# Mixing matmuls that stream both parts of a complex weight, and spectra joined after the load

### What does this kernel compute?

```
B, CI, CO, H, W = (16, 32, 32, 128, 128); M1, M2 = (32, 32)
def _L0_conv_ref(x, w1_re, w1_im, w2_re, w2_im):
    w1 = w1_re + 1j * w1_im
    w2 = w2_re + 1j * w2_im
    x_ft = jnp.fft.rfft2(x, axes=(-2, -1))
    top = jnp.einsum('bixy,ioxy->boxy', x_ft[:, :, :M1, :M2], w1)
    bot = jnp.einsum('bixy,ioxy->boxy', x_ft[:, :, -M1:, :M2], w2)
    out_ft = zeros(B, CO, H, W // 2 + 1) with top and bot in their corners
    return jnp.fft.irfft2(out_ft, s=(H, W))
def _L1_conv_ref(x, ...):
    q  = 3x3 depthwise of a 1x1 convolution of x
    kv = 7x7 depthwise of a 1x1 convolution of x;  k, v = halves of kv
    out = ifft2(fft2(8x8 patches of q) * fft2(8x8 patches of k)).real
    out = layernorm over channels(out) * ln_w + ln_b
    return 1x1 convolution of (out * v) + proj_b
x = x + _L0_conv_ref(_gn(x), ...)      # _gn: each channel of an image by its mean and variance
x = x + _L1_conv_ref(_gn(x), ...)
```

### Which lines change?

Each mixing matmul streams both parts of a weight, 128 columns in place of 64, against one stationary tile; the two products stay apart in the result (four banks to a chunk in place of two). `bd` has no negated copy. `spectra` holds both products, twice the bytes; four loads of 64 partitions bring the first product to `Y` and the second, with its rows of real and imaginary halves exchanged, to `Y_im`. A multiply-add with a sign for each partition joins them ahead of the row matmuls. The load of x waits for the spectra of image 0.

```diff
-WARM = (8, 10, 5, 18, 13, 12, 4)
+WARM = {"mix": 8, "spectra": 18, "xs": 13, "gate": 12, "inverse": 4}
...
-    spectra = nc.dram_tensor("spectra", [2, M1 // 4, 2 * 4, B, KX * C], F32).ap()
+    spectra = nc.dram_tensor("spectra", [2, 2, 4, 2, B, 2, 2, NPART, KX * C], F32).ap()
...
+        Y_im = sb(after_weights, "Y_im", [P, KX, C])
...
-        bd = [sb(early, "bd0", [P, KX, 2, QH, 4, 2 * B]), bd1]
+        bd = [sb(early, f"bd{n}", [P, KX, QH, 4, 2 * B]) for n in range(2)]
...
         # sp_spectra
             if i > 0:
                 sp.wait_ge(s1_filled, 4 * i)
-            sp.dma_start(Y[:, :, :], spectra[:, :, :, i].rearrange("j q m e -> (j q m) e")).then_inc(y_in, 16)
+                sp.wait_ge(y_joined, 2 * i)
+            for r in range(2):
+                for part, dst in enumerate((Y, Y_im)):
+                    sp.dma_start(dst[64 * r:64 * r + 64, :, :],
+                                 spectra[:, :, :, (r + part) % 2, i, :, :, part].rearrange("j q k h v e -> (j q k) (h v) e")
+                                 ).then_inc(y_in, 16)
...
         # load_weights
-            for part in range(2):
-                for half in range(2):
+            for half in range(2):
+                for part in range(NPART):
                     sp.dma_start(Wm[n][:, part, half], mix_w[n, :, part, half]).then_inc(wm_in[n][part][half], 16)
...
         # store_spectra
                     at = 32 * g + MIX * q
-                    eng.dma_start(spectra[j, hf * QH + q:(hf + 1) * QH:2, :, :, g * K8 * C:(g + 1) * K8 * C].rearrange(
-                        "q m b e -> (m b) q e"), ys[n][at:at + MIX, :, q].rearrange("p u k c -> p u (k c)")
-                        ).then_inc(stored, 16)
+                    eng.dma_start(spectra[j, q, :, :, :, hf, :, :, g * K8 * C:(g + 1) * K8 * C
+                                          ].rearrange("k r b v p e -> (k r b) (v p) e"),
+                                  ys[n][at:at + MIX, :, :, q].rearrange("p v r k c -> p (v r) (k c)")).then_inc(stored, 16)
...
             sp_spectra(sp, 0)
+            sp.wait_ge(y_in, 64)
             sp_x(sp, 0, 0)
...
         # pe_rows
-            pe.wait_ge(y_in, 16 * (i + 1))
+            pe.wait_ge(y_joined, 2 * i + 1)
...
             for f in range(4):
+                if f == 1:
+                    pe.wait_ge(y_joined, 2 * i + 2)
...
         # pe_mix
-            for part in range(2):
-                for half in range(2):
-                    if n == CHUNKS - 1 and part == half:
-                        pe_warm(WARM[1 + part], 7)
+            for half in range(2):
+                for part in range(NPART):
                     pe.wait_ge(wm_in[n][part][half], 16)
-                    for qp in range(2):
-                        m = 2 * n + qp
-                        for k in range(K8 // 2 * half, K8 // 2 * (half + 1)):
-                            for g in range(GRP):
-                                last = nc.tensor.matmul(
-                                    bank[m % 4][32 * g:32 * g + 2 * MIX, k * 2 * C:(k + 1) * 2 * C],
-                                    bd[n % 2][:, K8 * g + k, part, 2 * qp:2 * qp + 2].rearrange("p q k m -> p (q k m)"),
-                                    Wm[n][:, part, half, g, k % (K8 // 2), 2 * qp:2 * qp + 2].rearrange("p q o -> p (q o)"),
-                                    start=(part == 0 and k == 0), stop=(part == 1 and k == K8 - 1))
-                        if part == 1 and half == 1:
-                            last.then_inc(mixed, 1)
+                for qp in range(2):
+                    for k in range(K8 // 2):
+                        for g in range(GRP):
+                            last = nc.tensor.matmul(
+                                mix_bank(n, half, qp)[32 * g:32 * g + 2 * MIX, k * 4 * C:(k + 1) * 4 * C],
+                                bd[n % 2][:, K8 * g + K8 // 2 * half + k, 2 * qp:2 * qp + 2].rearrange(
+                                    "p q k m -> p (q k m)"),
+                                Wm[n][:, :, half, g, k, 2 * qp:2 * qp + 2].rearrange("p r q o -> p r (q o)"),
+                                start=True, stop=True)
+                last.then_inc(mixed, 1)
...
         # dve_bd
-            src, by_re, _ = bd_parts(n, 3)
-            nc.vector.tensor_copy(merged(by_re), merged(src)).then_inc(bd_dve, 1)
-            for k in range(4):
-                src, _, by_im = bd_parts(n, k)
-                nc.vector.tensor_copy(by_im[:, :, :, 1], src[:, :, :, 0]).then_inc(bd_dve, 1)
-                nc.vector.tensor_scalar(by_im[:, :, :, 0], src[:, :, :, 1], -1.0, None, ALU.mult).then_inc(bd_dve, 1)
+            for k in range(2, 4):
+                src, dst = bd_parts(n, k)
+                nc.vector.tensor_copy(merged(dst), merged(src)).then_inc(bd_dve, 1)
...
+        def dve_join(dve, i):
+
+            settle(dve)
+            dve.wait_ge(y_in, 64 * (i + 1))
+            for a, z in ((0, 8), (8, C)):
+                nc.vector.scalar_tensor_tensor(Y[:, :, a:z], Y_im[:, :, a:z], sign_sb[:, :], Y[:, :, a:z],
+                                               ALU.mult, ALU.add).then_inc(y_joined, 1)
...
             dve_taps(dve, T_DVE)
+            dve_join(dve, 0)
             for f in range(8):
                 dve_cols(dve, 0, 0, f)
...
             dve_normal(dve, 0, 0, 1)
+            dve_join(dve, 1)
             dve_normal(dve, 0, 0, 0)
```

More of the change, by code:

```diff
@@ L39 @@
 NKY = 2 * M1
+NPART = 2
 BANK = 512
@@ L121 @@
 T_ACT = [f for f in range(T_FILLS) if f not in T_DVE]
-TABLES = [int(n) for n in np.cumsum([0, 4 * HL * HQ // 2, 2 * W, 2 * PP, P, PP, P])]
+TABLES = [int(n) for n in np.cumsum([0, 4 * HL * HQ // 2, 2 * W, 2 * PP, P, PP, P, 1])]
 SMALL_W = [int(n) for n in np.cumsum([0, C16, C16, 2 * P, 1])]
@@ L156, in dft_constants @@
     eh = np.zeros((2, NKY, 2, 2, HL, HQ // 2))
-    order = np.arange(NKY).reshape(2, 4, M1 // 4).transpose(0, 2, 1).ravel()
+    order = np.arange(NKY).reshape(2, 4, 2, 2, 2).transpose(0, 4, 1, 2, 3).ravel()
     for s2 in range(2):
@@ L207, in dft_constants @@
     pair = np.kron(np.ones((2, 1)), np.eye(PP))
+    by_im = np.where(np.arange(P) < P // 2, -1.0, 1.0)[:, None]
     f32 = np.float32
@@ L210, in dft_constants @@
         "fh": fh.astype(f32), "gw": gw.reshape(W, 2 * 2 * KX).astype(f32),
-        "tables": np.concatenate([eh[:, order].swapaxes(0, 1).reshape(P, -1), cw.reshape(P, 2 * W),
-                                  inv2.reshape(P, 2 * PP), avg4, pair, fold], 1).astype(f32),
+        "tables": np.concatenate([eh[:, order].reshape(P, -1), cw.reshape(P, 2 * W),
+                                  inv2.reshape(P, 2 * PP), avg4, pair, fold, by_im], 1).astype(f32),
         "basis": basis.astype(np.float16), "tapscale": tapscale.astype(f32),
@@ L234, in build @@
         tables_sb = sb(ctx, "tables_sb", [P, TABLES[-1]])
-        eh_sb, cw_sb, inv_sb, avg4_sb, pair_sb, fold_sb = (tables_sb[:, a:z] for a, z in zip(TABLES, TABLES[1:]))
+        eh_sb, cw_sb, inv_sb, avg4_sb, pair_sb, fold_sb, sign_sb = (tables_sb[:, a:z] for a, z in zip(TABLES, TABLES[1:]))
         small_w_sb = sb(ctx, "small_w_sb", [P, SMALL_W[-1]])
@@ L244, in build @@
         early = ExitStack()
+        after_weights = ExitStack()
+        sb(after_weights, "under_Y_im", [P, 2 * P * C + P * C])
+        Y_im = sb(after_weights, "Y_im", [P, KX, C])
+        after_weights.close()
         Wm = [sb(early, f"Wm{n}", [P, 2, 2, GRP, K8 // 2, QH, C]) for n in range(CHUNKS - 1)]
@@ L268, in build @@
         first.close()
-        ys = [sb(early, f"ys{n}", [P, 2, 2, K8, C]) for n in range(CHUNKS)]
+        ys = [sb(early, f"ys{n}", [P, 2, NPART, 2, K8, C]) for n in range(2)]
         def sb_basis(stack, n):
@@ L283, in build @@
         after_mix.close()
-        bd1 = sb(early, "bd1", [P, KX, 2, QH, 4, 2 * B])
+        ys += [sb(early, f"ys{n}", [P, 2, NPART, 2, K8, C]) for n in range(2, CHUNKS)]
         XS = sb(early, "XS", [P, M1 // 4, 2, KX, 2, B])
@@ L346, in build @@
         mixed = sem("mixed"); y_act = sem("y_act"); y_dve = sem("y_dve")
-        y_out = sem("y_out"); y_out_pool = sem("y_out_pool")
+        y_out = sem("y_out"); y_out_pool = sem("y_out_pool"); y_joined = sem("y_joined")
         basis_in = [sem(f"basis_in{n}") for n in range(4)]
@@ L381, in build @@
         NSMALL = 6
-        BD_ACT, BD_DVE = (2, 3), (22, 9)
+        BD_ACT, BD_DVE = (2, 2), (6, 2)
         block = ctx.enter_context(nc.Block())
@@ L402, in x_split, with mix_bank @@
                     [(t[:, PB, :, 0:PAD], src[:, :, W - PAD:W])])
+        def mix_bank(n, half, qp):
+            return bank[4 * (n % 2) + 2 * half + qp]
         def settle(eng):
@@ L500, in store_spectra @@
             j, hf = CHUNK[n]
-            eng.wait_ge(y_act, n + 1)
-            eng.wait_ge(y_dve, n + 1)
+            eng.wait_ge(y_act, 2 * n + 2)
+            eng.wait_ge(y_dve, 2 * n + 2)
             for g in groups:
@@ L603, in _ @@
             pool.wait_ge(ones_set, 3)
```

(93 more changed lines are left out.)

### What does the profiler show before the change?

The page is one execution under the profiler, slowest core; times in us unless marked ns, Lnnn a source line. Parts: engine busy times, 40 slices in busy tenths (PEclk is TensorE's granted clock), DMA queues, the critical chain, the costliest instruction groups (busy, mean ns, idle before and its releaser), DMA issues.

```text
span 381.4 us, 9982 instructions; the slowest of 8 cores (373.1 to 381.4 us)
## 1 busy us (share of the span) xinstructions
PE 309.5 (81%) x4420; PEld 226.8 (59%) x4420; DVE 172.2 (45%) x309; ACT 174.3 (46%) x306; POOL 49.2 (13%) x46
## 2 busy tenths in 40 slices
PE   0989743379946997699979999985789999998985
PEld 0957533378945797655557555653576558653663
DVE  0964603032200583402437165879550349265933
ACT  1474501020222694435664526853454677524631
POOL 4000401011100054000000000815004000001500
PEclk9988865668875886568995999999959999999999
DMA  6999999821599539814890330006974541300026
GB/s 172 321 340 347 341 307 347 237 51 33 129 234 237 220 82 187 202 27 109 184 211 26 94 130 0 2 0 136 193 192 124 126 106 39 96 16 0 2 55 165
DMA packets 28219, 55.48 MB, mean 145 GB/s; under 512 B 4104, under 2 KB 18440, under 8 KB 25096
## 3 DMA queue, kind: packets, MB, share of 16 engines
q1 hardware_dynamic: 27632, 54.46, 53.1%
q0 software_dynamic: 256, 0.26, 0.4%
q10 hardware_dynamic: 288, 0.13, 0.1%
HBM read 33.47 MB, written 6.29 MB: 104 GB/s over the span
## 4 chain that ended last, share of the span: by engine, by line
PE 61%; issue 9%; DMA 8%; ACT 7%; SPq 5%; DVE 5%; POOL 3%; DVEq 0%; ACTq 0%; POOLq 0%
PE bank L762 23%; PE bank L935 6%; PE bank L752 5%; PE bank L660 5%; PE bank L721 4%; SPq L434 4%; PE bank L817 3%; DMA xs<-xl 3%; PE bank L854 3%; POOL xl L575 3%; PE bank L673 2%; DMA xt<-in_x_by_row 2%; ACT xh L1075 2%; PE bank L700 2%; PE bank L826 2%
## 5 line engine op out<-in xcount | busy, mean ns | idle before, releaser
L762 PE MATMUL bank<-xk,T 128*64 128x256 f32 x768 | 100.5, 417 | 2.5 <-ACT xk L1091 1.7
L762 PEld LDWEIGHTS bank<-xk,T 128*64 128x64 f32 x768 | 57.5, 144 | 45.7 <-issue 14.4
L1128 ACT ACTIVATE qks<-bank 64x512 f32<-64x512 f32 x64 | 37.8, 591 | 37.3 <-PE bank L762 36.9
L752 PE MATMUL bank<-w,xs 96*128 96x48 f16 x1088 | 38.8, 198 | 12.8 <-DMA xs<-xl 9.3
L752 PEld LDWEIGHTS bank<-w,xs 96*128 96x128 f16 x1088 | 36.8, 106 | 16.5 <-DMA xs<-xl 10.0
L1405 DVE TENSOR_TENSOR qks<-qks 128x512 f32<-128x512 f32 x32 | 20.5, 687 | 56.7 <-DMA qks<-qks 56.7
L1397 DVE COPY xk<-bank 128x480 f32<-128x480 f32 (+1 forms) x52 | 31.1, 624 | 28.2 <-PE bank L752 25.7
L1091 ACT ACTIVATE xk<-bank 128x480 f32<-128x480 f32 x60 | 32.8, 573 | 20.2 <-PE bank L752 19.7
L935 PE MATMUL bank<-Wm,bd 128*32 128x64 f32 x1024 | 24.6, 279 | 20.9 <-issue 19.4
L935 PEld LDWEIGHTS bank<-Wm,bd 128*32 128x32 f32 x1024 | 22.8, 150 | 22.6 <-issue 20.7
L596 POOL TENSOR_TENSOR o_sb<-o_sb,tmp 128x1024 f32<-128x1024 f32 x5 | 14.6, 2942 | 147.9 <-DVE tmp L1482 147.9
(11 more groups left out here) (107 smaller groups left out, 366.8 us busy)
## 6 DMA issues: line engine op xcount, KB each, us to landing
Wm<-in_mix_w SPq DMA_DIRECT2D x16, 1024.0 KB, 25.9
xt<-in_x_by_row SPq DMA_DIRECT2D x8, 512.0 KB, 11.1
x1n<-in_x SPq DMA_DIRECT2D x8, 512.0 KB, 9.5
qks<-qks SPq DMA_DIRECT2D x64, 64.0 KB, 2.0
qks<-qks SPq DMA_DIRECT2D x32, 128.0 KB, 2.3
out_y<-x1c SPq DMA_DIRECT2D x32, 128.0 KB, 2.2
xs<-xh SPq DMA_DIRECT2D x12, 272.0 KB, 5.7
basis<-in_basis SPq DMA_DIRECT2D x4, 784.0 KB
```

What stands on the lines that cost most here:

```text
L752: last = nc.tensor.matmul(bank[PW_BANK[r % 4]][:, k * GC:(k + 1) * GC], xs[:, p, PS * rb:PS * rb + WR, :].rearrange("k r c -> k (r c)"), w ...
L762: last = nc.tensor.matmul(bank[to][64 * e:64 * e + 64, i * NP:(i + 1) * NP], T[:, g * GC + ch, t, :], xk[:, ch, :, t:t + PB].rearrange("p ...
L1128: last = nc.scalar.activation(dst[e][u % RING][64 * e:64 * e + 64], bank[4 + ty][64 * e:64 * e + 64, :], ACT.Copy)
```

### What were the times without the change?

| | us |
|---|---|
| median of 3 timed runs | 383.45 (382.45 to 384.54) |
| profiled execution, its own time | 383.38 |
| its span on the slowest core (core 3) | 381.4 |
| spans of the eight cores | 373.1 to 381.4 |
| PE / ACT / DVE / POOL busy in that span | 309.5 / 174.3 / 172.2 / 49.2 |
| mixing matmuls (line 935): first start, last start | 46.0, 94.1 |
| mixing matmuls: busy, and mean of one | 24.6, 0.279 |
| row matmuls of image 0 (line 700): first start | 107.1 |

### What did the forecast say?

Where the change acts, the prediction took gaps in TensorE's stream and a low clock, not arithmetic, to bound the kernel. Mixing's 15 us less 2 of added costs gave 13 us, so 370.5 us, range 364 to 377.5.

### Faster or slower?

The edit saved 1.5% of the run time.

The changed kernel takes 377.69 us (median of 4 runs, 375.75 to 378.40) against 383.44 us for the kernel before: a ratio of 0.985, 95% interval 0.980 to 0.990. It is 5.75 us faster, where 13 us were forecast. The profiled execution took 377.58 us; its slowest core (core 1) spans 375.8 us.

What follows compares the result with a forecast made beforehand.

Steps and rivals of the forecast that it cites:

- The cause: In mixing, gaps after every 128 matmul records are instruction fetches queued behind the weights; four blocks of 128 records replace eight.
- The end of mixing: From 46 us, four blocks with two or three gaps of 4 to 5 us end mixing at 76 to 82 us.
- the weights were expected to be in near 73 us: During mixing, the weight transfers run dry near 73 us, judging by the rates per slice.
- The copies and warm-up matmuls that went: In mixing, the seven or so negated and swapped copies per chunk and 15 of the warm-up matmuls go as well.
- All later work moves up with the mixing: 15 less 2 gives 13 us.: Behind mixing, all later work starts earlier by mixing's 15 us less 2 us, giving 13 us.
- the join: A join of 1024 elements is added, costing 1.4 us, of which about 0.4 us lies before the first row matmul.
- the doubled bytes in loads and stores: Twice the bytes in the stores and in the spectra load, which took 5.42 us, may cost another 1 to 2 us.
- The strongest way in which the time could have ended slower: Gaps are the weights' own arrival, mixing ends near 92 us, stores, loads and late x cost 5: 387 us; slower 0.05.

### Why was the prediction right about the cause and wrong about the sum?

The changed kernel took 377.69 us against 383.44, 5.75 us less; the forecast was 13 us less, at 370.5.

**The cause: right.** The prediction read the idle gaps after every 128 mixing records as instruction fetches queued behind the weights, and expected half as many records to take away half of them. With the matmuls of the changed kernel split in two again, and nothing else changed, the time rose by 12.0 us to 389.69 and TensorE idled 24.7 us under "issue" during mixing, against 8.7. With the split matmuls and without 12 of the 16 MB of weights gaps of 3.2 to 5.2 us shrank to at most 2.1 once the DMA engines were quiet, and mixing took 35.3 us in place of 50.5 for the same records; some 10 us of that were gaps, the rest faster matmuls. The number of records, while the DMA engines are full, is what the change won by.

That the idle engine waits for its instructions is seen in the packets of the instruction queue, 34 with 1024 mixing records and 30 with 512, each of 16,384 bytes. In the mixing of the kernel before, each of the 40 gaps of over 1 us on the eight cores ends 0.8 to 2.3 us (median 1.4) after such a packet has been moved. On the slowest core packets ended at 51.58, 59.99, 67.29 and 76.08 us, and TensorE resumed at 53.08, 61.47, 68.86 and 77.52. And they are late because of the weights: with the split matmuls, the next packet started 4.9 us (median) after TensorE resumed while the weights were moving, and 1.4 us after it without them.

The Trainium skill's page "Runtime: NRT & Kernel Launch", section "Instruction fetch mechanics", has instructions refilled in 16 KiB blocks of 256 instructions over a DMA queue, at a cost that it calls mostly hidden. The block agrees with the trace, where a matmul record and its weight load are two instructions, so that 128 records make a block. The cost does not: in the split kernel it was 3.2 to 5.2 us a block beside full DMA engines, and mostly 1.5 to 1.8 beside quiet ones.

**The end of mixing: inside its range, in part by luck.** It was forecast for 76 to 82 us, 12 to 18 us sooner, with 15 in the sum; four blocks of 3.5 to 7 us and two or three gaps of 4 to 5 us, counted from 46 us, allow 68 to 89. It ended at 79.4 on the slowest core. The blocks took 22.3 us and three gaps 8.7, but mixing began at 42.5 there and waited 5.9 us for weights, neither of which the sum had; they work against each other. In the median over the cores mixing grew shorter by 12.3 us (48.7 to 36.4). What is left is no longer instructions alone: the weights were expected to be in near 73 us, but the last half chunk waited for its own on every core, 2.7 to 5.0 us, on the slowest until 75.70. No core of the kernel before had such a wait. So the next limit, the arrival of the weights, already takes part of the gain.

**The copies and warm-up matmuls that went: worth nothing that was seen.** The kernel before without the 15 warm-up matmuls took 384.67 us, a ratio of 1.0045 (0.9992 to 1.0098): idling took their place. The copies were not tried by themselves, but with them gone and the matmuls split again mixing took 50.5 us, no less than the 48.7 before.

**The failed step: "All later work moves up with the mixing: 15 less 2 gives 13 us."** Of the 7.25 us that are missing (5.75 came for 13), some 2.7 lie in the mixing (12.3 for 15) and some 4.5 behind it: the costs there were sized at 2 us and came to 6.5 (12.3 less 5.75). The prediction counted the join only where it stands ahead of the row matmuls of image 0 (0.4 us). It left out that the join of image 1 stands in VectorE's order between the two halves of the normalisation of image 0. There VectorE waited 3.25 us for the spectra of image 1, joined them in 3.38 us, and finished the difference xl, which the first convolution of image 0 needs, that much later. With that join behind xl the stretch from the normalisation's power operation to the first load of xl went from 12.1 back to 10.2 us (10.4 before the change), and the kernel took 375.30 us, 2.4 less. The times of these two kernels overlap (373.05 to 377.58 and 375.75 to 378.40), so it is the stretch that shows this cost. With the second product not loaded at all and both joins gone it took 371.53 us, another 3.8 less; 3.3 us lie between the issue of the load of image 0 and the first row matmul, where the prediction had 1 to 2 for the doubled bytes in loads and stores.

So the account is: some 12 us won by fewer instruction blocks, some 2.4 lost to the order on VectorE, and 1.5 to 3.8 to the second product's loads and the join of image 0. In many executions pairs of cores stand at a granted clock of 0.81 in place of 1.00 for long stretches. The smaller figure compares only executions in which no core's mean was below 0.86: 375.75 us for the changed kernel, 373.05 and 373.52 with the join of image 1 behind xl, 371.36 to 371.55 without the second product. By these the order on VectorE costs 2.2 to 2.7 us.

What is left over, 0.3 to some 3 us, was not isolated, but the traces show where to look. In the profiled execution the program from the first depthwise matmul on takes 219.8 us, against 216.9 before. Some 2.5 of these 2.9 us lie in the first stretch of depthwise matmuls, on which six cores had that clock of 0.81, against two in the profile before. Some 0.9 lie behind it, where an instruction gap in a later block of matmuls, 2.0 to 2.6 us on the eight cores before, is now 3.5 to 4.2. The kernel before without its 15 warm-up matmuls has that longer gap too, 3.7 to 4.3 us. So dropping these matmuls, which the prediction booked as a gain, is enough to lengthen a gap far behind them. Also open is why the loads of xs take 0.8 us longer or more in all kernels with the change, the one with a single product included.

The strongest way in which the time could have ended slower was gaps that are the weights' own arrival. It would have come to 386 us by its terms (2.4 less and 5 more than 383.4). It did not happen, since the gaps went with the records; but once they were shorter the weights did hold up mixing, by 5.9 us on the slowest core.

### What carries over to other kernels?

Where many small matmuls run while the DMA engines are full, look for idle "issue" time at a fixed number of records. Here fewer and larger matmuls won at the same column count, until the weights' own arrival was the limit. The 15 warm-up matmuls among them cost nothing that was seen, since they stood where the engine would wait. When a stage on the critical path is shortened, check every in-order engine for work that was given a new wait on a transfer: that transfer moved up less than the stage did. Price an added step at each of its places in an engine's order, not only at its first.

### What was not expected of the hardware?

- A wait for instructions doesn't vanish with quiet DMA engines: after most blocks of 128 records of 64 columns, whose work took 2.3 to 2.8 us, 1.5 to 1.8 us of idling are left. The packet times add up to that: 1.4 us from the end of one gap to the start of the next packet, 1.1 us (median) to move it, 1.4 us until TensorE resumes, some 4 us in all, more than the work of such a block.
- The same join took 1.42 us for image 0 (93.61 us) and 3.38 us for image 1 (126.05 us), there beside GpSimd's difference xl; placed after it, 1.55 us. VectorE's own part of xl, which also reads two tiles, took 3.40 us behind GpSimd's and 5.36 us beside it. The Trainium skill's page "SBUF — State Buffer", section "Who interferes with whom", says that a VectorE instruction with two SBUF inputs contends with a GpSimd instruction that reads SBUF; the trace agrees.
- The clock of 0.81 in place of 1.00 comes to pairs of cores, and not to the same ones in each execution. The first depthwise stretch took 29.9 to 30.7 us on the six cores that had it, and 27.3 and 27.8 on the two at 1.00, in the profile of the changed kernel.
